# High halves of six weights written by casting transfers of GpSimd

## The diff under test

GpSimd issues six transfers that read each weight of layer 1 from HBM and write w_hi, converting fp32 to fp32r on the way. ACT's roundings for s = 1 to 6 go; that of w0 stays. VectorE and TensorE wait on the transfers' semaphores. SyncE still loads raw, for w_lo, and no longer waits for ACT's roundings of s = 1 on.

```diff
+        in_whi = [sem(f"in_whi{s}") for s in range(1, NW)]
...
+                if s == RAW:
+                    sp.wait_ge(whi_made, PIECE)
                 if s >= RAW:
-                    sp.wait_ge(whi_made, PIECE * (s - RAW + 1))
                     sp.wait_ge(wlo_made, PIECE * (s - RAW + 1))
...
+            def load_high(s):
+                pool.dma_start(w_hi[W_SLOT[s]][:], wt[s - 1].rearrange("(c p) f -> p c f", p=P)).then_inc(in_whi[s - 1], 16)
+            pool.wait_ge(in_w[0], 16)
+            load_high(1)
             pool.wait_ge(half_made, 1)
             pool.wait_ge(ve_made, 1)
             nc.gpsimd.tensor_tensor(rs[:, 0], ve[:, 0], half_neg[:], ALU.pow).then_inc(rs_made, 1)
...
             nc.gpsimd.tensor_tensor(sup_scale[:], dn[:], rs[:, 0], ALU.mult).then_inc(sscale_made, 1)
+            pool.wait_ge(sup_done, NH)
+            load_high(2)
             pool.wait_ge(ve_made, 2)
             nc.gpsimd.tensor_tensor(rs[:, 1], ve[:, 1], half_neg[:], ALU.pow).then_inc(rs_made, 1)
+            pool.wait_ge(y_done, NH)
+            load_high(3)
+            pool.wait_ge(aw_done, NH)
+            load_high(4)
             pool.wait_ge(guard2, 1)
             nc.gpsimd.tensor_tensor(dpow[:], deg_safe[:], half_neg[:], ALU.pow).then_inc(dpow_made, 1)
+            load_high(5)
+            pool.wait_ge(z_done, 1)
+            load_high(6)
...
-            high(1)
...
-            high(2)
...
-            high(3)
...
-            high(4)
...
-            high(5)
...
-            high(6)
...
-                dve.wait_ge(whi_made, PIECE * s + p + 1)
+                if s == 0:
+                    dve.wait_ge(whi_made, p + 1)
+                else:
+                    dve.wait_ge(in_w[s % RAW], 16 * (s // RAW + 1))
+                    dve.wait_ge(in_whi[s - 1], 16)
...
-                pe.wait_ge(whi_made, PIECE * (s + 1))
+                pe.wait_ge(in_whi[s - 1], 16)
...
-                pe.wait_ge(whi_made, PIECE * (LIN + 1))
+                pe.wait_ge(in_whi[LIN - 1], 16)
```

More of the change, by code:

```diff
@@ L234, in _, with high_of_w0 @@
             nc.gpsimd.tensor_tensor(sup_scale[:], dn[:], rs[:, 0], ALU.mult).then_inc(sscale_made, 1)
+            pool.wait_ge(sup_done, NH)
+            load_high(2)
             pool.wait_ge(ve_made, 2)
             nc.gpsimd.tensor_tensor(rs[:, 1], ve[:, 1], half_neg[:], ALU.pow).then_inc(rs_made, 1)
+            pool.wait_ge(y_done, NH)
+            load_high(3)
+            pool.wait_ge(aw_done, NH)
+            load_high(4)
             pool.wait_ge(guard2, 1)
             nc.gpsimd.tensor_tensor(dpow[:], deg_safe[:], half_neg[:], ALU.pow).then_inc(dpow_made, 1)
+            load_high(5)
+            pool.wait_ge(z_done, 1)
+            load_high(6)
         @block.scalar
         def _(act):
[L244 to L255, removed]
+            def high_of_w0():
+                act.wait_ge(in_w[0], 16)
                 for p in range(PIECE):
                     part = slice(p * PC, (p + 1) * PC)
-                    nc.scalar.activation(w_hi[slot][:, part], raw[:, s % RAW, part], ACT.Copy).then_inc(whi_made, 1)
+                    nc.scalar.activation(w_hi[0][:, part], raw[:, 0, part], ACT.Copy).then_inc(whi_made, 1)
             def wdst(part, chunks):
@@ L290, in _ @@
                 act.wait_ge(sq_made, h + 1)
-            high(0)
+            high_of_w0()
             for i in range(2):
```

## What the kernel has to compute

```python
h = relu(layernorm(x))
x = x + adj_normalized @ (h @ W0) + b0          # layer 0, adj from the set of edges, plus identity
h = relu(layernorm(x)); xn = layernorm(h) * gamma + beta
Tx0 = xn; out = Tx0 @ W[0].T                    # layer 1
Tx1 = prop(Tx0); out += Tx1 @ W[1].T            # prop: weighted sum over the edges
for k in 2..4: Tx0, Tx1 = Tx1, 2 * prop(Tx1) - Tx0; out += Tx1 @ W[k].T
x = x + xn @ lin_W.T + lin_b + leaky_relu(out + cheb_b)
```

## Baseline

| | |
|---|---|
| time, median of 3 runs | 90.91 us (90.83 to 92.72) |
| span of the profiled execution | 88.8 us, granted clock 1.000 |
| PE busy | 81.5 us (92%) |
| DVE busy | 68.4 us (77%) |
| ACT busy | 52.6 us (59%) |
| POOL busy | 6.8 us (8%) |
| chain that ended last | PE 71%, DMA 8%, DVE 6%, ACT 3%, POOL 3% |
| HBM read | 8.70 MB, DMA 30% of 16 engines' span |

### Profiler output for the unedited kernel

How to read it: one execution, slowest core, us unless ns; L and a number is a source line. 1 busy time by engine, 2 the same in 40 slices (tenths; PEclk the granted TensorE clock), 3 DMA queues, 4 the chain that set the end, 5 groups by cost and what they waited for, 6 DMA issues and landing times.

```text
span 88.8 us, 1146 instructions
## 1 busy us (share of the span) xinstructions
PE 81.5 (92%) x386; PEld 64.4 (72%) x386; DVE 68.4 (77%) x114; ACT 52.6 (59%) x90; POOL 6.8 (8%) x14
## 2 busy tenths in 40 slices
PE   5999939998994999999999999999999999999960
PEld 3678627883781888888888888888878887888830
DVE  2899997896997899999949443393288399696990
ACT  5297599978999899999992064380246220220000
POOL 7000015070004000000000003000000000000000
DMA  0769930039600000278900390001830000000023
GB/s 15 258 239 328 363 121 7 0 52 392 265 0 4 0 4 0 28 289 262 367 6 0 103 364 5 0 0 11 325 137 7 0 0 0 0 0 0 0 116 120
DMA packets 5141, 9.29 MB, mean 105 GB/s; under 512 B 656, under 2 KB 912, under 8 KB 5136
## 3 DMA queue, kind: packets, MB, share of 16 engines
q1 hardware_dynamic: 5136, 9.23, 30.0%
HBM read 8.70 MB, written 0.52 MB: 104 GB/s over the span
## 4 chain that ended last, share of the span: by engine, by line
PE 71%; DMA 8%; DVE 6%; ACT 3%; POOL 3%; issue 2%; SPq 2%; DVEq 0%; POOLq 0%; ACTq 0%
PE bank L660 41%; PE bank L769 13%; PE bank L697 12%; DMA raw<-w 8%; PE bank L619 2%; DVE sup_lo L437 2%; PE bank L711 2%; DVE stats L459 1%; ACT w_hi L258 1%; POOL rs L237 1%; PE bank L722 1%; POOL sup_scale L234 1%; ACT t_hi L294 1%; SPq L195 1%; DVE x L448 1%
## 5 line engine op out<-in xcount | busy, mean ns | idle before, releaser
L397 DVE TENSOR_TENSOR w_lo<-raw,w_hi 128x1024 fp32r<-128x1024 f32 x14 | 16.6, 1218 | 1.0 <-ACT w_hi L258 1.0
L660 PE MATMUL bank<-w_hi,t_hi 128*128 128x512 f32 x56 | 14.6, 396 | 1.3 <-ACT t_hi L294 1.3
L258 ACT ACTIVATE w_hi<-raw 128x1024 fp32r<-128x1024 f32 x14 | 14.0, 1053 | 2.4 <-DMA raw<-w 1.4
L697 PE MATMUL bank<-wdst_r,src_r 128*128 128x512 f32 x64 | 15.4, 392 | 0.0
L660 PE MATMUL bank<-w_hi,t_lo 128*128 128x512 f32 x56 | 14.4, 393 | 0.0
L660 PE MATMUL bank<-w_lo,t_hi 128*128 128x512 f32 x56 | 14.4, 396 | 0.0
L697 PEld LDWEIGHTS bank<-wdst_r,src_r 128*128 128x128 f32 x64 | 11.9, 188 | 2.6
L266 ACT ACTIVATE wdst_r<-onehot,ew_hi 128x256 fp32r<-128x256 bf16 x32 | 13.4, 503 | 0.0
L660 PEld LDWEIGHTS bank<-w_hi,t_hi 128*128 128x128 f32 x56 | 10.4, 188 | 3.9 <-ACT t_hi L294 1.6
L660 PEld LDWEIGHTS bank<-w_lo,t_hi 128*128 128x128 f32 x56 | 10.5, 188 | 2.4
L660 PEld LDWEIGHTS bank<-w_hi,t_lo 128*128 128x128 f32 x56 | 10.4, 188 | 2.3
(11 more groups left out here) (103 smaller groups left out, 93.6 us busy)
## 6 DMA issues: line engine op xcount, KB each, us to landing
raw<-wt SPq DMA_DIRECT2D x6, 1024.0 KB, 5.3
raw<-w SPq DMA_DIRECT2D x1, 1024.0 KB, 7.2
x_sb<-x SPq DMA_DIRECT2D x2, 256.0 KB, 2.9
row_bias<-rows SPq DMA_DIRECT2D x1, 512.0 KB, 6.1
row_bias<-rows SPq DMA_DIRECT2D x1, 256.0 KB, 7.4
out<-res SPq DMA_DIRECT2D x1, 256.0 KB, 2.0
out<-res SPq DMA_DIRECT2D x2, 128.0 KB, 1.8
ed_i<-edges SPq DMA_DIRECT2D x1, 32.0 KB, 1.8
```

The lines of the kernel that those rows point to most:

```text
L258: nc.scalar.activation(w_hi[slot][:, part], raw[:, s % RAW, part], ACT.Copy).then_inc(whi_made, 1)
L397: nc.vector.tensor_tensor(w_lo[slot][:, part], raw[:, s % RAW, part], w_hi[slot][:, part].bitcast(F32), ALU.subtract).then_inc(wlo_made, 1)
L660: mm = nc.tensor.matmul(ps[h][:], (t_hi, t_lo)[a][:, c, h * P:(h + 1) * P], (w_hi, w_lo)[w][slot][:, c], start=first and n == 0 and c == 0 ...
L697: mm = nc.tensor.matmul(aw_ps[m][:], src_r[:, (c // GRP) % 2, c % GRP, m * P:(m + 1) * P], wdst_r[:, c].rearrange("p t n -> p (t n)"), sta ...
```

## Forecast, written ahead of the run

TensorE's unbroken chain from 28.86 us was taken as the bound: 90.9 us before, + 0.8 for the weight of s = 4, + 0.3 for GpSimd's order = 92.0 us. Range 90.8 to 94.8, 8 times in 10.

## Measured

Run time went up by 2.4%.

The kernel with the change takes 92.82 us, median of 4 (92.61 to 93.32), against 90.87 us before on the same chip; the ratio is 1.0236, with a 95% interval of 1.0197 to 1.0275. It is slower by about 2.0 us, at or a little over 2%.

A forecast was written before the change was run, and what follows sets the result against it.

The forecast's parts named there:

- GpSimd's order: GpSimd's dpow stands behind the issue of w_hi of s = 4; a 2 us issue pushes it about 0.5 us; 0.3 us in the sum.
- a transfer that is long by itself: w_hi of s = 4, issued after the aggregate's end at 51.93 us, lands at 57.8 to 58.8; 0.8 us in the sum.
- the place and the wait: w_hi of s = 4 lies over the one-hot memory, so its transfer waits for the last aggregate matmul; first reader at 57.73 us.
- No gain from ACT: From 28.86 us no TensorE matmul starts on a weight just rounded, so removing 12.6 us of ACT roundings gains about nothing.
- The size of the stall: TensorE's wait for w_hi of s = 4: 0 to 1.1 us, with GpSimd's part estimated at 0.5 to 1.5 us.
- raw's own loads are done or small by then: While w_hi of s = 4 transfers, between 51.93 and 57.73 us, SyncE's raw loads are finished or small.
- many microseconds: Room for the other five weights: s = 3 from about 39 us for 51.9; s = 5 and 6 have 8 us and more.
- A slow cast: Casting transfer of s = 4 at half rate: about 3 us more, TensorE stalls 3 us, 94.0 us, slower by over 2%.

## Looking back

### Why the prediction was right in direction and short in size

The forecast was 92.0 us with a range of 90.8 to 94.8, and most weight on a change within 2%. The kernel took 92.82 us, 1.0236 times before (1.0197 to 1.0275). That 92.0 came so near is in part luck: of its two terms, 0.3 us for GpSimd's order measured nothing, and 0.8 us for a transfer that is long by itself measured 0.1 us once the DMA engines were free of another load. They stood in for a stall of 2.0 us that this other load caused.

- **The main cause.** TensorE waits 2.0 us for the high half of the fifth weight (s = 4), whose transfer can be issued only when the last aggregate matmul has freed its memory. The transfer took 7.54 us from issue to landing where the program has 5.7 us until the reader. The transfer came late because a load of raw weights by SyncE was still on the DMA engines: with that load held back, TensorE lost 0.12 us and the kernel took 91.22 us. With this one weight rounded by ACT again and the other five left to GpSimd, the kernel took 90.98 us, 1.0033 of before. The forecast named the place and the wait.
- **No gain from ACT.** The forecast said that ACT's roundings lie beside TensorE's chain, so that taking 12.6 us from ACT buys nothing. ACT's busy time fell by 11.3 us, and with the one wait removed the kernel was level with before, not faster. That step held.
- **The size of the stall, the step that failed.** It was put at 0 to 1.1 us, 0.8 in the sum, on the words that "raw's own loads are done or small by then" (SyncE's loads into the two raw buffers). They were not: the raw load of the sixth weight (s = 5) filled the DMA engines until about 54.6 us, 2.6 us after the transfer's issue. With that raw load held back, the same transfer took 5.6 us in place of 7.5. So the forecast's estimate of issue and transfer with the engines free, 5.8 to 6.8 us, was slightly long, and what it left out was 1.9 us of delay by that load. Of these, only some 0.6 us (an estimate from when the closing packets came, the 16 packets under 512 B at the end of the transfer's data) is data that stood behind the load. The rest is one of these 16 packets, which came 1.5 us after the other 15; with the raw load held back it came 0.2 us after them at most.
- **Why the raw load stood there.** Before, it was issued at 48.80 us, and with the change at 50.33, because VectorE's low half of the fourth weight (s = 3) had waited 2.89 us for that weight's high half, which took 8.6 us to land beside raw loads. The forecast gave this weight "many microseconds", counting to its reader on TensorE (51.9 us), and passed over its reader on VectorE, which releases the raw buffer. With the fourth weight rounded by ACT again, the raw load went out at 48.28, the fifth weight landed in 5.9 us and the kernel took 91.14 us: TensorE waited 0.3 us, so in these profiles 1.7 of the 2.0 us of stall go back to this earlier transfer.
- **GpSimd's order.** 0.3 us were set down for an exponentiation on GpSimd that stands behind the new issue, and added to the stall though the forecast itself said that the two overlap. It cost nothing: the issue held GpSimd 0.74 us, and GpSimd then idled 0.44 us until the exponentiation's input came.
- **A slow cast**, a transfer that converts at half the rate, was the strongest way to the bad side, with 94 us. The transfer in question moves 1 MB in 5.6 to 5.7 us from issue to landing with no load ahead of it, against 5.3 us for the plain loads before; no half rate shows.

The Trainium skill, page "DMA: Bandwidth & Descriptors", section "Issuing engines are not separate DMA queues", says that transfers issued by SyncE and by GpSimd end on the same 16 DMA engines and interleave there. The runs agree that they share the engines: 7.5 us with the other queue's load ahead, 5.6 without it; and from 43.0 to 43.2 us with the change both queues moved data, 0.05 MB for SyncE and 0.03 MB for GpSimd. The Trainium skill, on the same page, section "Anatomy of one DMA — SWDGE (gpsimd) path", fits a transfer as 2.0 us and its bytes at 436 GB/s, which makes an estimate of 4.4 us for 1 MB. Here the measured 5.6 to 5.7 us decide.

Three things stay open. Why one closing packet trails the others is not known: in single profiles it trailed by 1.5 us with the change, by about 1 us with GpSimd's transfers of the sixth and seventh weight held back, and by 0.6 us with these and the raw load held back. The three kernels whose time came back (the fourth or the fifth weight rounded by ACT, or the raw load alone held back) are still 0.3 to 0.6% over before, and the traces show no wait that answers to all of it. And when the two following transfers were held back, with the raw load left in place, the fifth weight landed 0.7 us sooner in its profile; why followers matter only with that load ahead was not tried.

### What to carry to other kernels

Before moving work from an idle engine to the DMA engines, ask of each transfer what else is under way on them between the release of its buffer and its first reader, on any queue; a free 5.7 us is no room for a transfer that takes 5.6 to 5.7 us undisturbed. Follow every reader of the new data, also the one that is off the critical path: here a late low half on VectorE released a raw buffer 1.5 us late, and the load that then started stood in the way of the next, critical transfer. One buffer that comes free late can be left to the engine that fills it in 2 us from data already there, as ACT does here.

### What the runs showed of the hardware

The bulk of GpSimd's transfer came late even on idle DMA engines: with the raw load held back and the issue at 52.36 us, only 0.08 MB of it had moved by 54.5 us, and about 0.9 MB more in the next 2.5 us. The DMA view of that kernel from 52.0 to 54.5 us, and then from 54.5 to 57.0:

```profile
q0 software_dynamic: 37, 0.08, 11.4%
...
q0 software_dynamic: 434, 0.88, 118.9%
```

The end of a transfer can hang on one small rest: with the change, 15 of 16 closing packets of the fifth weight's transfer came between 57.1 and 57.7 us and the last between 59.1 and 59.3, and TensorE started at 59.63.

The same small exponentiation on GpSimd for the degrees (128x2) took 2.60 us in the profile with the change, where it started at 17.00 us, and 0.69 to 0.70 us before and in all five experiments, where it started between 17.86 and 18.40. It stands on the chain. The multiplication behind it took 0.20 us in place of 1.09, and the two together ate 1.0 of the 1.3 us by which the first weight had landed earlier in that execution; why was not tried.
